# Attention heads side by side in TensorE's row and column groups, in units of two pairs or four heads

### What does this kernel compute?

```python
# softmax attention (L0_ffn with hd 16, L3_attn with hd 64)
attn = jax.nn.softmax(jnp.einsum('bhnd,bhmd->bhnm', q, k) * hd ** (-0.5), axis=-1)
o = jnp.einsum('bhnm,bhmd->bhnd', attn, v)
# linear attention (L1_attn, dh 16)
q_f = jax.nn.elu(heads(q)) + 1.0
k_f = jax.nn.elu(heads(k)) + 1.0
kv_cum = jnp.cumsum(k_f[..., :, None] * v_f[..., None, :], axis=2)
out_num = jnp.einsum('bhld,bhlde->bhle', q_f, kv_cum)
k_cum = jnp.cumsum(k_f, axis=2)
out_den = jnp.sum(q_f * k_cum, axis=-1, keepdims=True) + 1e-06
attn = out_num / out_den
```

### What was edited?

In softmax attention a unit is now two neighbouring pairs. Their score matmuls alternate between the two heads, into two PSUM tiles of two banks each (instead of three of one bank); one reduction takes four maxima; four exponentials and four multiplications follow. Each head's transposes wait for its own two multiplications. There are two transpose tiles instead of three, the first copied by VectorE, the second by ScalarE. Value matmuls are issued for a whole group of heads (four or two) with the heads in the inner loop, and ScalarE instead of VectorE copies the output. In linear attention the loop goes by groups of four heads; scores of the four heads are issued one head after the other, the value matmuls with the heads in the inner loop, and ScalarE takes the output copy and the addition of the small constant. The rest of the diff is the same loops on ScalarE and VectorE, re-indexed.

```diff
     pairs = [(b, h) for b in range(BATCH) for h in range(HEADS)]
     per = P // width
-    n_pairs = len(pairs)
-    NP, NT = 3, 2
+    n = len(pairs) // 2
+    NP, NT = 3, 3
     SKEW = 2
     with ExitStack() as ctx:
-        S = [psum(nc, ctx, f"S{i}", [P, 2, SEQ], F32) for i in range(3)]
-        T = [psum(nc, ctx, f"T{i}", [P, 2, SEQ], F32) for i in range(3)]
+        S = [psum(nc, ctx, f"S{i}", [P, 4, SEQ], F32) for i in range(2)]
+        T = [psum(nc, ctx, f"T{i}", [P, 2, SEQ], F32) for i in range(2)]
         O = [psum(nc, ctx, f"O{i}", [P, HALF], F32) for i in range(2)]
-        PR = sbuf(nc, ctx, "PR", [P, NP, 2, SEQ], F32)
-        PT = sbuf(nc, ctx, "PT", [P, NT, 2, SEQ], F32)
-        neg_max = sbuf(nc, ctx, "neg_max", [P, n_pairs, 2], F32)
-        total = sbuf(nc, ctx, "total", [P, n_pairs, 2], F32)
+        PR = sbuf(nc, ctx, "PR", [P, NP, 4, SEQ], F32)
+        PT = sbuf(nc, ctx, "PT", [P, NT, 2, 2, SEQ], F32)
+        neg_max = sbuf(nc, ctx, "neg_max", [P, n, 4], F32)
+        total = sbuf(nc, ctx, "total", [P, n, 4], F32)
         s = ctx.enter_context(stage_semaphores(
             nc, "scores_in max_done exp_done inverse_done probs_done turned act_copied dve_copied out_in out_read"))
         block = ctx.enter_context(nc.Block())
...
         def _(pe):
-            def scores(i):
-                b, h = pairs[i]
-                t, rows = head_rows(h, width)
-                if i >= 3:
-                    pe.wait_ge(s["exp_done"], 2 * (i - 2))
-                for q in range(2):
-                    at = b * SEQ + q * P
-                    ins = nc.tensor.matmul(S[i % 3][:, q, :], QT[rows, t, at:at + P],
-                                           KT[rows, t, b * SEQ:(b + 1) * SEQ], start=True, stop=True)
-                ins.then_inc(s["scores_in"], 1)
-
-            def turn(i):
-                pe.wait_ge(s["probs_done"], 2 * (i + 1))
-                if i >= 3:
-                    pe.wait_ge(s["act_copied" if (i - 3) % 2 else "dve_copied"], (i - 3) // 2 + 1)
+            def scores(u):
+                if u >= 2:
+                    pe.wait_ge(s["exp_done"], 4 * (u - 1))
                 for q in range(2):
                     for k in range(2):
-                        ins = nc.tensor.transpose(T[i % 3][:, k, q * P:(q + 1) * P],
-                                                  PR[:, i % NP, q, k * P:(k + 1) * P], c["ident"][:, :])
-                ins.then_inc(s["turned"], 1)
-
-            def values(i):
-                h = pairs[i][1]
-                t, rows = head_rows(h, width)
-                g = i // per
+                        b, h = pairs[2 * u + k]
+                        t, rows = head_rows(h, width)
+                        at = b * SEQ + q * P
+                        ins = nc.tensor.matmul(S[u % 2][:, 2 * k + q, :], QT[rows, t, at:at + P],
+                                               KT[rows, t, b * SEQ:(b + 1) * SEQ], start=True, stop=True)
+                ins.then_inc(s["scores_in"], 1)
+
+            def turn(u):
+                for i, copied in ((0, "dve_copied"), (1, "act_copied")):
+                    pe.wait_ge(s["probs_done"], 4 * u + 2 * (i + 1))
+                    if u >= 1:
+                        pe.wait_ge(s[copied], u)
+                    for q in range(2):
+                        for k in range(2):
+                            ins = nc.tensor.transpose(T[i][:, k, q * P:(q + 1) * P],
+                                                      PR[:, u % NP, 2 * i + q, k * P:(k + 1) * P], c["ident"][:, :])
+                    ins.then_inc(s["turned"], 1)
+
+            def values(g):
+                last = (g + 1) * per // 2
                 if g >= 2:
                     pe.wait_ge(s["out_read"], g - 1)
-                pe.wait_ge(s["act_copied" if i % 2 else "dve_copied"], i // 2 + 1)
+                pe.wait_ge(s["dve_copied"], last)
+                pe.wait_ge(s["act_copied"], last)
                 for k in range(2):
-                    ins = nc.tensor.matmul(O[g % 2][rows, 0:SEQ],
-                                           V[:, 2 * pairs[i][0] + k, h * width:(h + 1) * width],
-                                           PT[:, i % NT, k, :], start=(k == 0), stop=(k == 1))
+                    for i in range(g * per, (g + 1) * per):
+                        b, h = pairs[i]
+                        rows = head_rows(h, width)[1]
+                        ins = nc.tensor.matmul(O[g % 2][rows, 0:SEQ], V[:, 2 * b + k, h * width:(h + 1) * width],
+                                               PT[:, i // 2 % NT, i % 2, k, :], start=(k == 0), stop=(k == 1))
                 ins.then_inc(s["out_in"], 1)
 
-            for i in range(n_pairs + SKEW + 1):
-                if i < n_pairs:
-                    scores(i)
-                if SKEW <= i < n_pairs + SKEW:
-                    turn(i - SKEW)
-                if i > SKEW:
-                    values(i - SKEW - 1)
+            for u in range(n + SKEW + 1):
+                if u < n:
+                    scores(u)
+                if SKEW <= u < n + SKEW:
+                    turn(u - SKEW)
+                if u > SKEW and (u - SKEW) * 2 % per == 0:
+                    values((u - SKEW) * 2 // per - 1)
+
+        def group_of(u):
+            return 2 * u // per
 
...
+            def divide(u):
+                dve.wait_ge(s["exp_done"], 4 * (u + 1))
+                nc.vector.reciprocal(total[:, u, :], total[:, u, :]).then_inc(s["inverse_done"], 1)
+                dve.wait_ge(s["inverse_done"], u + 1)
+                for r in range(4):
+                    nc.vector.tensor_scalar(PR[:, u % NP, r, :], PR[:, u % NP, r, :], total[:, u, r:r + 1], None,
+                                            ALU.mult).then_inc(s["probs_done"], 1)
+
...
         with ExitStack() as inner:
-            S = [psum(nc, inner, f"S{i}", [P, HALF]) for i in range(4)]
+            S = [psum(nc, inner, f"S{i}", [P, HALF]) for i in range(per)]
             O = [psum(nc, inner, f"O{i}", [P, HALF]) for i in range(2)]
             DEN = [psum(nc, inner, f"DEN{i}", [P, HALF]) for i in range(2)]
-            PT = sbuf(nc, inner, "PT", [P, 4, 3 * P])
-            OC = sbuf(nc, inner, "OC", [P, 2, SEQ])
+            PT = sbuf(nc, inner, "PT", [P, 2, per, 3 * P])
+            OC = sbuf(nc, inner, "OC", [P, 3, SEQ])
             R = sbuf(nc, inner, "R", [P, 2, SEQ])
+            IR = sbuf(nc, inner, "IR", [P, SEQ])
             s = inner.enter_context(stage_semaphores(
                 nc, "scores_in masked out_in copied den_in eps_added inverse_done out_done"))
             block = inner.enter_context(nc.Block())
-            SKEW = 2
 
             @block.tensor
             def _(pe):
-                def scores(i):
-                    b, h = pairs[i]
-                    t, rows = h // per, slice(HW * (h % per), HW * (h % per) + HD)
-                    if i >= 4:
-                        pe.wait_ge(s["masked"], i - 3)
+                def scores(g):
+                    b, t = groups[g]
                     b0 = b * SEQ
-                    nc.tensor.matmul(S[i % 4][:, 0:2 * P], K[rows, t, b0:b0 + P], Q[rows, t, b0:b0 + SEQ],
-                                     start=True, stop=True)
-                    nc.tensor.matmul(S[i % 4][:, 2 * P:3 * P], K[rows, t, b0 + P:b0 + SEQ],
-                                     Q[rows, t, b0 + P:b0 + SEQ], start=True, stop=True
-                                     ).then_inc(s["scores_in"], 1)
-
-                def values(i):
-                    b, h = pairs[i]
-                    rows = head_rows(h, HW)[1]
-                    g = i // per
+                    for j in range(per):
+                        rows = slice(HW * j, HW * j + HD)
+                        if g >= 1:
+                            pe.wait_ge(s["masked"], per * (g - 1) + j + 1)
+                        nc.tensor.matmul(S[j][:, 0:2 * P], K[rows, t, b0:b0 + P], Q[rows, t, b0:b0 + SEQ],
+                                         start=True, stop=True)
+                        nc.tensor.matmul(S[j][:, 2 * P:3 * P], K[rows, t, b0 + P:b0 + SEQ],
+                                         Q[rows, t, b0 + P:b0 + SEQ], start=True, stop=True
+                                         ).then_inc(s["scores_in"], 1)
+
+                def values(g):
+                    b, t = groups[g]
                     if g >= 2:
                         pe.wait_ge(s["copied"], g - 1)
-                    pe.wait_ge(s["masked"], i + 1)
-                    cols = slice(h * HW, (h + 1) * HW)
-                    nc.tensor.matmul(O[g % 2][rows, 0:SEQ], V[:, 2 * b, cols], PT[:, i % 4, 0:2 * P],
-                                     start=True, stop=False)
-                    nc.tensor.matmul(O[g % 2][rows, P:SEQ], V[:, 2 * b + 1, cols], PT[:, i % 4, 2 * P:3 * P],
-                                     start=False, stop=True).then_inc(s["out_in"], 1)
+                    pe.wait_ge(s["masked"], per * (g + 1))
```

(191 more changed lines are left out.)

### What does the profiler show before the change?

How to read it: one execution, slowest core, us unless ns; L and a number is a source line. 1 busy time by engine, 2 the same in 40 slices (tenths; PEclk the granted TensorE clock), 3 DMA queues, 4 the chain that set the end, 5 groups by cost and what they waited for, 6 DMA issues and landing times. The chain is left out here.

```text
span 5139.4 us, 39912 instructions
## 1 busy us (share of the span) xinstructions
PE 4109.8 (80%) x12103; PEld 2001.3 (39%) x12103; DVE 3642.3 (71%) x2851; ACT 2627.6 (51%) x4749; POOL 2565.3 (50%) x1265
## 2 busy tenths in 40 slices
PE   2598898989898898988989897968797522599795
PEld 1133333333333333333333332547354400279352
DVE  0199999999999999999999994521331499522353
ACT  0367676766767676666767673423202157312242
POOL 4178888887888888788888872011000011011000
PEclk9899999999999999999999998889657555699896
DMA  2223223232312323231332321036001000149100
GB/s 44 88 82 129 87 104 123 85 131 80 143 73 104 122 86 130 82 145 69 111 115 90 126 88 40 1 90 195 0 0 56 10 0 1 28 133 232 33 1 9
DMA packets 94979, 419.49 MB, mean 82 GB/s; under 512 B 18812, under 2 KB 39733, under 8 KB 58509
## 3 DMA queue, kind: packets, MB, share of 16 engines
q1 hardware_dynamic: 86292, 402.00, 22.8%
q0 software_dynamic: 5792, 8.30, 0.5%
q10 hardware_dynamic: 2680, 6.62, 0.5%
HBM read 400.87 MB, written 16.01 MB: 81 GB/s over the span
## 5 line engine op out<-in xcount | busy, mean ns | idle before, releaser
L832 POOL TENSOR_TENSOR H<-H,CR 128x2048 f32<-128x2048 f32 x352 | 1591.6, 4529 | 351.9 <-DVE H L892 351.6
L892 DVE TENSOR_TENSOR_SCAN H<-DA,DB 128x2048 f32<-128x2048 f32 x384 | 1696.5, 4418 | 80.8 <-PE Y L715 72.7
L715 PE MATMUL Y<-H,ident 128*128 128x512 f32 x3072 | 1453.6, 625 | 101.7 <-POOL H L832 101.7
L767 ACT ACTIVATE DA<-DT,A 128x512 f32<-128x512 f32 x1536 | 974.6, 710 | 147.0 <-DVE H L892 145.8
L715 PEld LDWEIGHTS Y<-H,ident 128*128 128x128 f32 x3072 | 607.8, 201 | 945.6 <-issue 781.8
L879 DVE TENSOR_TENSOR DB<-DTUP,BR 128x2048 f32<-128x2048 f32 x384 | 882.3, 2298 | 82.1 <-ACT DTUP L775 60.8
L419 PE MATMUL R<-FO,WIN 96*128 96x512 f32 x792 | 369.9, 603 | 37.6 <-ACT G L467 32.6
L436 PE MATMUL R<-U,DG 128*128 128x508 f32 (+3 forms) x792 | 356.7, 593 | 6.4 <-ACT U L427 6.4
L419 PEld LDWEIGHTS R<-FO,WIN 96*128 96x128 f32 x792 | 148.9, 191 | 242.7 <-issue 176.2
L436 PEld LDWEIGHTS R<-U,DG 128*128 128x128 f32 x792 | 148.2, 190 | 204.9 <-issue 174.9
L2702 POOL MEMSET round_up<- 128x1 f32 x1 | 0.1, 98 | 435.1 <-POOLq L52 435.1
(11 more groups left out here) (497 smaller groups left out, 6036.8 us busy)
## 6 DMA issues: line engine op xcount, KB each, us to landing
BR<-bc_rows SPq DMA_DIRECT2D x130, 1024.0 KB, 6.9
CR<-bc_rows SPq DMA_DIRECT2D x130, 1024.0 KB, 6.4
WU<-s_up SPq DMA_DIRECT2D x25, 1152.0 KB, 9.3
WD<-s_down SPq DMA_DIRECT2D x25, 576.0 KB, 7.1
WD<-a_w SPq DMA_DIRECT2D x23, 579.0 KB, 4.2
WU<-a_w SPq DMA_DIRECT2D x23, 576.0 KB, 5.2
DG<-m_diag SPq DMA_DIRECT2D x17, 768.0 KB, 4.4
WIN<-m_in SPq DMA_DIRECT2D x17, 576.8 KB, 4.7
```

What stands on the lines that cost most here:

```text
L715: ins = nc.tensor.matmul(Y[:, :], c["ident"][:, :], H[:, v % RING, r, :], start=(n == 0), stop=(n == STATE - 1))
L767: nc.scalar.activation(DA[:, v % RING, r, :], DT[:, m, half[j % 2]], ACT.Exp, scale=A[:, t % 2, at:at + 1]).then_inc(s["da_ready"], 1)
L832: nc.gpsimd.tensor_tensor(H[:, v % RING, :, :], H[:, v % RING, :, :], CR[:, q, :, :], ALU.mult).then_inc(s["hc_done"], 1)
L892: nc.vector.tensor_tensor_scan(H[:, v % RING, :, :].rearrange("p r t -> p (r t)"), DA[:, v % RING, :, :].rearrange("p r t -> p (r t)"), DB ...
```

### How long did it take before?

| what | before |
|---|---|
| median of 3 runs | 5122.24 us |
| the profiled execution's own time | 5141.17 us |
| its span | 5139.4 us |
| softmax attention of width 32, stretch | 3231 to 3358 us |
| linear attention, stretch | 3706 to 3860 us |
| softmax attention of width 64, stretch | 4859 to 4990 us |
| TensorE busy | 4109.8 us (80%) |
| VectorE busy | 3642.3 us (71%) |
| ScalarE busy | 2627.6 us (51%) |
| mean granted TensorE clock | 0.872 |

### Faster or slower?

New time over old: 0.9629, so faster.

The kernel after takes 4930.9 us (median of 4 runs, 4926.41 to 4942.13) against 5121.03 us for the kernel before, measured beside it: a ratio of 0.9629, with a 95% interval of 0.9607 to 0.965, or 190 us less. The profiled execution of the kernel after took 4942.13 us.

The account below looks back on a forecast made before the run. The prediction took TensorE to set the pace in all three stretches; overlapping matmuls of neighbouring heads would save 39 + 39 us in softmax and 59 in linear attention, in all 137 us, giving 4985 us, range 4910 to 5065.

Parts of the forecast that it names:

- the term for linear attention: Linear attention: each head's four passes stand together, so scores overlap less than values; stretch 95 us, saving 59.
- TensorE was the limit in the three stretches: All three changed stretches: TensorE sets the pace, busy for 124.4 of 127, 151.4 of 154 and 128.0 of 131 us.
- The softmax terms: Both softmax stretches: scores and values halve at best, overlap partial, fewer buffers; 88 and 92 us, saving 39 + 39.
- the prediction's sum: Softmax unit of two pairs on TensorE, scores and values halved: 1.1 + 1.3 + 1.1 = 3.5 us, 24 units 84 us.
- The bound that the old kernel's VectorE time set: Softmax: 24 units at 84 us lie just above VectorE's 82.2 us, which loses its output copies to ScalarE.
- the row that the prediction leaned on: Row groups overlap elsewhere in the kernel: four 256-column score matmuls of two heads take 0.61 us, like two value matmuls.
- The way to slower: Softmax: TensorE with gaps falls to half clock; units 6.8 us, stretches 163 us, kernel 5190 us; slower given 0.04.

### Why was the prediction right, and which term was too small?

The forecast was 4985 us, in a range of 4910 to 5065; 4930.9 us lies 54 us below it, and about 44 of these belong to the term for linear attention.

**The main cause.** Matmuls of different heads that stand next to each other in TensorE's stream, in different row groups (scores) or column groups (values), run at the same time. Four heads' sixteen value passes take 1.07 us, where one head's four passes took 1.05; two heads' eight score passes take 1.13 us, where one head's four took 1.13. When the same matmuls were put apart again, with all else as after the change, the kernel took 5180.24 us instead of 4930.9. When the neighbours stayed together but the scores shared one row group, it took 5023.93 us. Values that share a column group were not tried; that column groups do for values what row groups do for scores rests on the sixteen passes in 1.07 us.

The overlap needed room on VectorE, which the same change made by larger steps and by moving copies to ScalarE. VectorE's old busy time alone, 88.7 us in the wide softmax and 59.9 us in linear attention, is longer than these stretches last now (85.0 and 55.0 us). How much the overlap would bring without the lighter work on VectorE was not tried.

The Trainium skill says the same in "TensorE: Matmul & The Clock Gate", Part 3: Packing small matmuls: matmuls whose operands lie in different 32-partition groups run concurrently. It gives 3.07 times for four row groups. The trace agrees in kind, and its ratio is higher: 4 x 1.22 / 1.26 = 3.9 for the scores of four heads in linear attention, at the half clock.

**TensorE was the limit in the three stretches: right.** Before the change it was busy for 124.4 of 127, 151.4 of 154 and 128.0 of 131 us, and saving its time saved 42.4, 103.4 and 47.4 us of the stretches.

**The softmax terms, 39 us each: nearly right, the narrow one by errors that cancel.** The prediction halved scores and values, which made a unit of two pairs 3.5 us, and took 88 and 92 us for the two stretches. They saved 42.4 and 47.4 us, and a unit measured 3.28 us in both. Windows of two units, narrow and wide, show that the same 3.28 us have different causes (columns: length, busy us of TensorE, weight loads, VectorE, ScalarE and GpSimd, granted clock, DMA):

```profile
3261.66:3268.22 6.56, 5.37 (x53) 3.48 (x49) 6.01 (x15) 5.10 (x20) 0.00 (x0) 1.00 0.00 0
4733.53:4740.09 6.56, 6.38 (x50) 4.02 (x48) 6.09 (x15) 5.36 (x21) 0.00 (x0) 1.00 0.01 2
```

In the wide softmax TensorE is busy for 6.38 of 6.56 us, as the prediction's sum has it. In the narrow one four heads' values overlap and cost a quarter, not a half, so TensorE needs only 5.37 us; it waits 1.19 us for VectorE's copy, while VectorE, busy for 6.01 us, in turn waits 0.48 us for scores. That the narrow stretch came out near its term is in part luck. The bound that the old kernel's VectorE time set was the right neighbour: VectorE is busy for 72.5 of 90 and 73.3 of 84 us now, so TensorE's time below that could bring little more.

**The linear term, 59 us: too small, and this is the step that failed.** It rested on the idea that a head's fp32 passes follow each other in its own group and hold up those of the next head, so that scores, issued head by head, would overlap less than values; the stretch was put at 95 us. The stretch fell from 158.4 to 55.0 us, a saving of 103. Four heads' scores, whose program order is head by head in the kernel after too, overlap fully: eight 256-column passes take 1.26 us where two took 1.22. In the first microsecond of such a group the passes are ordered not by head but by pass (timeline of TensorE, kernel after, in two short windows):

```profile
3679.70 0.83 PE L2042 MATMUL S<-Q,K 16*128 16x256 f32 x4
...
3680.29 0.67 PE L2042 MATMUL S<-Q,K 16*128 16x256 f32 x4
```

The first passes of all four heads run from 3679.70 on, and the second ones in the later group; all eight are under way before a 128-column matmul of the first head, which stands ahead of the second head's matmuls in the program, starts at 3680.71. Issuing softmax scores and all values head by head as well left the kernel at 4944.07 us, with sixteen value passes still in 1.09 us. So the order within a run of neighbours costs next to nothing. Part 3 of "TensorE: Matmul & The Clock Gate" in the Trainium skill says that matmuls start and end strictly in program order; the start order in this trace is another, and the measurement decides here.

The splitting of fp32 matmuls into passes cannot be the whole reason. The integer attention's bf16 score matmuls, whose 0.61 us for four the prediction itself quoted, are issued head by head too, two of one head and then two of the next. Yet two start together and the other two 0.19 us later (timeline of TensorE, kernel before, in two short windows):

```profile
4200.75 0.40 PE L2607 MATMUL S<-Q 16*128 16x256 bf16 x2
...
4200.94 0.42 PE L2607 MATMUL S<-Q 16*128 16x256 bf16 x2
```

Two that start together should be of different heads, since matmuls in one row group ran one after another. So the row that the prediction leaned on already spoke against its linear term. Nor is the order a fixed rearrangement of the program: in a group of the kernel after whose scores had to wait for VectorE's mask head by head, 128-column passes start at 3695.39, between 256-column ones at 3695.32 and 3695.64. Whether the array or its queue brings the order about, these runs do not show.

**How the linear saving splits.** A group of four heads takes 13.13 us with everything apart, 8.01 with the values beside each other and the scores in one row group, and 4.21 in the kernel after (from one group's denominators or values to the next's, all on the half clock). The first step, 5.1 us, is the value columns, with about 0.9 us of it from scores standing next to each other even without overlap (four heads' scores took 4 x 1.57 = 6.28 us apart and 5.42 us in a row); the second, 3.8 us, is the score rows. The stretches fell from 154.0 to 100.5 to 55.0 us, that is by 53 and 46 us; twelve times 5.1 would be 61, but with everything apart the first group's scores and the last group's values still stand side by side, as no other work is left to put between them.

What remains is shared at the half clock: the period of 4.21 us is filled by VectorE's mask, reciprocal and product (1.95 + 1.74 + 0.42 = 4.11 us) as well as by a gapless TensorE. The end of the stretch shows which of the two holds more firmly. From 3692.24 on TensorE has the full clock, and a group's matmuls fit into 2.30 us (3692.31 to 3694.61); yet VectorE's masks still start 3.98 us apart, where they started 4.21 us apart at the half clock, and TensorE waits for them (timeline of VectorE, kernel after):

```profile
3685.59 1.95 DVE L2104 TENSOR_TENSOR PT<-S,MASK 128x384 f32<-128x384 f32 x4
...
3689.80 1.95 DVE L2104 TENSOR_TENSOR PT<-S,MASK 128x384 f32<-128x384 f32 x4
...
3693.78 1.94 DVE L2104 TENSOR_TENSOR PT<-S,MASK 128x384 f32<-128x384 f32 x4
...
3697.76 1.94 DVE L2104 TENSOR_TENSOR PT<-S,MASK 128x384 f32<-128x384 f32 x4
```

So a faster TensorE alone gained 0.23 us a group; a further change would have to shorten VectorE's steps. "TensorEngine Tiling (Array Packing)", Performance Considerations, in the Trainium skill warns that emptying PSUM may become the bottleneck after a fourfold speed-up of TensorE. The trace agrees in part: VectorE has become the limit, but of its 4.11 us only the mask's 1.95 empty PSUM.

**The way to slower, a fall to the half clock: seen in part, and not decisive.** The prediction's strongest way to a slower kernel was that TensorE, with gaps now, falls to the half clock. The granted clock of the narrow softmax did fall from 0.94 to 0.86. Most of that is the start of the stretch, which ran at the half clock before the change too (windows, kernel before and kernel after):

```profile
3230.25:3245.86 15.61, 12.98 (x41) 6.91 (x41) 7.31 (x19) 5.47 (x21) 0.00 (x0) 0.50 0.01 2
...
3229.61:3248.51 18.90, 15.64 (x80) 10.17 (x80) 12.82 (x28) 10.92 (x43) 0.00 (x0) 0.50 0.01 1
```

These were 15.6 of 134.0 us and are 18.9 of 91.6 us. New are two short falls towards the end, the second where TensorE had waited 2.25 us for VectorE's copy; there eight transposes took 1.94 us instead of 1.09 (timeline of TensorE, kernel after):

```profile
3310.17 1.09 PE L1131 MATMUL T<-ident,PR 128*128 128x128 f32 x8
3313.51 1.94 PE L1131 MATMUL T<-ident,PR 128*128 128x128 f32 x8 [2.25 <-DVE PT L1208]
3315.38 1.73 PE L1145 MATMUL O<-PT,V 128*32 128x256 f32 x16
```

The first of them stretched two pairs of units to 7.61 and 7.07 us instead of 6.56, by 1.6 us. In all the stretch takes 91.6 us, where 24 units of 3.28 us would be 79. Its end has a part in that: the last unit's scores start at 3309.10, 12.1 us before the first matmul of the projection. How much of the remainder is the clock's and how much the start and the end of its pipeline, no run separates further. In the wide softmax the clock stayed at 0.98, and in linear attention it rose from 0.51 to 0.66.

### What carries over to other kernels?

Before fusing or shortening small matmuls, look at what stands between them: matmuls that fill only some row groups or write only some column groups cost next to nothing extra beside others that use different groups (1.07 us against 1.05 here), as long as no matmul that needs the same groups lies between, such as a transpose of the whole array or, between scores, a value matmul that reads all rows. Group them by issue order, and do not spend effort on the order inside the group. Then read off the other engines' busy time in that stretch, since it is the floor that the gain runs into, and lighten those engines in the same change where it is close.

### What was not expected of the hardware?

- The overlap is nearly complete in both directions, also for fp32 matmuls of two passes each: four in column groups in 1.07 us against 1.05 for one, four in row groups in 1.26 us against 1.22 for one.
- TensorE at the same busy share can be granted either clock: 151.4 of 154 us busy at 0.51 in linear attention, 124.4 of 127 at 0.94 in softmax attention. When the same sixteen-row score matmuls of linear attention ran beside each other the clock of the stretch was 0.66 (the half clock until 3692.24, the full one for most of the rest), and 0.50 in the run whose value matmuls were issued head by head.
- In the narrow softmax with its neighbours apart the clock was 0.71 and TensorE busy for 171.5 of 194.5 us; the same matmuls had 0.94 and 129.9 of 134.0 in the kernel before. The product of busy time and clock is 122 us in both.
